# Conditional low-rank and mixing kernel: tables on partitions 32 to 95, and six of eight pairs turned on TensorE

### What does this kernel compute?

```python
def reference(x, itok_B_3_7, itok_B_0_15, L0_cond_A, L0_cond_B, L1_cond_weights):
    # x (128, 64, 1024); A (8, 1024, 16); B (8, 16, 1024); weights (16, 64, 64), all f32
    B_sel = L0_cond_B[itok_B_3_7]
    A_sel = L0_cond_A[itok_B_3_7]
    Bx = jnp.einsum('bni,bri->bnr', x, B_sel)
    x = x + jnp.einsum('bnr,bor->bno', Bx, A_sel)
    W = L1_cond_weights[itok_B_0_15]
    return x + jnp.einsum('bct,bcd->bdt', x, W)
```

### Which lines change?

Six pairs instead of four are turned on TensorE, so only pairs 6 and 7 load a turned copy. The turns of pairs 4 and 5 stand between the steps of the second quad. The W and A tables lie on partitions 32 to 95, and every pick of W takes two pieces of 32 rows instead of one of 64. The first pair is loaded in two halves; one half of the A table is loaded through ScalarE's queue after the B table has come. Four idle matmuls stand between the first turns and the first mixing. VectorE picks W for the first pair before its first copy of x_t, and the low-rank sum of the first quad stands ahead of the sums of pair 2. All stores but those of the last quad are issued by SyncE.

```diff
--- before.py
+++ after.py
@@ -19,10 +19,10 @@
 ROWS = P // QUAD
 
 
-IDLE = 31
-
-
-TURNED = 8
+IDLE = (31, 4)
+
+
+TURNED = 12
 
 
 def cond_resid_kernel(nc, x, x_turned, ids_rows, a_rows, b_cols, w_rows, out):
@@ -41,8 +41,9 @@
     quadrant = [slice(j * ROWS, (j + 1) * ROWS) for j in range(QUAD)]
 
 
+
+    middle = slice(ROWS, ROWS + C)
     PART = BANK // 2
-    a_home = [(quadrant[0], slice(0, PART)), (quadrant[2], slice(PART, BANK))]
 
     with ExitStack() as ctx:
         def sb(name, shape, dt=F32):
@@ -61,7 +62,7 @@
         ids = sb("ids", [1, 2, batches], I32)
         a_table = sb("a_table", [P, adapters, PART])
         b_table = sb("b_table", [P, adapters, K, R])
-        w_table = sb("w_table", [C, mixes, C])
+        w_table = sb("w_table", [P, mixes, C])
         idle_rows = sb("idle_rows", [P, P], mybir.dt.bfloat16)
         unread = sb("unread", [1, 1])
 
@@ -91,6 +92,7 @@
         parity_ready = sem("parity_ready")
         idle_ready = sem("idle_ready")
         a_loaded, b_loaded, w_loaded = sem("a_loaded"), sem("b_loaded"), sem("w_loaded")
+        x_first = [sem(f"x_first{h}") for h in range(H)]
         x_loaded = [sem(f"x_loaded{p}") for p in range(pairs)]
         xt_loaded = [sem(f"xt_loaded{p}") for p in range(turned_pairs, pairs)]
         a_picked, b_picked, w_picked = sem("a_picked"), sem("b_picked"), sem("w_picked")
@@ -120,6 +122,12 @@
             to = out[PAIR * p:PAIR * (p + 1), :, h * BANK:(h + 1) * BANK].rearrange("b c t -> c b t")
             return eng.dma_start(to, y[rows_of[h], PAIR * p:PAIR * (p + 1), :])
 
+        def load_a(eng, part):
+
+            eng.dma_start(a_table[quadrant[1 + part]],
+                          a_rows[:, :, :, part * PART:(part + 1) * PART].rearrange("r h a t -> (r h) a t")
+                          ).then_inc(a_loaded, 16)
+
         @block.sync
         def _(sp):
             def load(p):
@@ -131,13 +139,14 @@
                 sp.dma_start(x_t_direct[:, p - turned_pairs].rearrange("t (h n) c -> t h n c", h=H), x_turned[:, at]
                              ).then_inc(xt_loaded[p - turned_pairs], 16)
 
-            load(0)
-            sp.dma_start(w_table[:], w_rows).then_inc(w_loaded, 16)
+            for h in range(H):
+                cols = slice(h * BANK, (h + 1) * BANK)
+                sp.dma_start(x_pair[:, 0, cols], x[0:PAIR, :, cols].rearrange("b c t -> (b c) t")
+                             ).then_inc(x_first[h], 16)
+            sp.dma_start(w_table[middle], w_rows).then_inc(w_loaded, 16)
             sp.dma_start(b_table[:], b_cols).then_inc(b_loaded, 16)
             load(1)
-            for home, cols in a_home:
-                sp.dma_start(a_table[home], a_rows[:, :, :, cols].rearrange("r h a t -> (r h) a t")
-                             ).then_inc(a_loaded, 16)
+            load_a(sp, 0)
             for p in range(2, pairs):
                 if p >= turned_pairs:
                     load_turned(p)
@@ -146,6 +155,8 @@
                 sp.wait_ge(y_by_act, p + 1)
                 sp.wait_ge(y_by_dve, p + 1)
                 store(sp, p, 0).then_inc(stored_low, 16)
+                if p < pairs - PAIR:
+                    store(sp, p, 1).then_inc(stored_high, 16)
             sp.wait_ge(stored_low, 16 * pairs)
             sp.wait_ge(stored_high, 16 * pairs)
 
@@ -162,15 +173,14 @@
                                         ALU.max, ALU.min).then_inc(ids_ready, 1)
             pool.wait_ge(ids_ready, 2)
             adapter_of = loaded_ids(pool, 0, adapters)
-
-            pool.wait_ge(a_loaded, 16 * len(a_home))
-            for q in range(quads):
-                for j in range(QUAD):
-                    for home, cols in a_home:
-                        last = nc.gpsimd.tensor_copy(
-                            a_sel[quadrant[j], q, cols].rearrange("k (n t) -> k n t", n=1),
-                            a_table[home, bass.ds(adapter_of[QUAD * q + j], 1), :])
-                last.then_inc(a_picked, 1)
+            pool.wait_ge(a_loaded, 32)
+            for j in range(batches):
+                for part in range(2):
+                    last = nc.gpsimd.tensor_copy(
+                        a_sel[quadrant[j % QUAD], j // QUAD, part * PART:(part + 1) * PART].rearrange("q (n t) -> q n t", n=1),
+                        a_table[quadrant[1 + part], bass.ds(adapter_of[j], 1), :])
+                if j % QUAD == QUAD - 1:
+                    last.then_inc(a_picked, 1)
 
         @block.scalar
         def _(act):
@@ -204,6 +214,7 @@
             adapter_of = loaded_ids(act, 0, adapters)
             copy_xt(0)
             act.wait_ge(b_loaded, 16)
+            load_a(act, 1)
             pick_b(0)
             pick_b(1)
             copy_xt(1)
@@ -214,13 +225,17 @@
             copy_xt(3)
             pick_b(5)
             for q in range(quads):
+                if q >= 1:
+                    for p in range(PAIR * (q + 1), min(PAIR * (q + 2), turned_pairs)):
+                        copy_xt(p)
                 copy_y(q, 0)
                 copy_y(q, 2)
-                store_high(2 * q)
                 if q == 0:
                     pick_b(6)
                     pick_b(7)
-                store_high(2 * q + 1)
+                if q == quads - 1:
+                    store_high(2 * q)
+                    store_high(2 * q + 1)
 
         @block.vector
         def _(dve):
@@ -237,10 +252,11 @@
             def pick_w(p):
 
                 for b in range(PAIR):
-                    last = nc.vector.tensor_tensor(
-                        w_mix[rows_of[b], p, :].rearrange("q (n d) -> q n d", n=1),
-                        w_table[:, bass.ds(mix_of[PAIR * p + b], 1), :],
-                        identity[0:C, 0:C].rearrange("q (n d) -> q n d", n=1), ALU.add)
+                    for part in range(C // ROWS):
+                        last = nc.vector.tensor_tensor(
+                            w_mix[quadrant[PAIR * b + part], p, :].rearrange("q (n d) -> q n d", n=1),
+                            w_table[quadrant[1 + part], bass.ds(mix_of[PAIR * p + b], 1), :],
+                            identity[quadrant[1 + part], middle].rearrange("q (n d) -> q n d", n=1), ALU.add)
                 last.then_inc(w_picked, 1)
 
             def copy_xt(p):
@@ -268,18 +284,19 @@
                 dve.wait_ge(out_summed, q + 1)
                 nc.vector.tensor_copy(y[:, QUAD * q + j, :], ps_out[:, j, :]).then_inc(y_by_dve, 1)
 
-            copy_xt(0)
             dve.wait_ge(w_loaded, 16)
             pick_w(0)
+            copy_xt(0)
             pick_w(1)
+            pick_w(2)
             copy_xt(1)
-            pick_w(2)
             pick_w(3)
             copy_bxt(0)
             copy_bx(0)
             copy_xt(2)
             dve.wait_ge(parity_ready, 1)
             copy_v(0)
+            pick_w(4)
             copy_y(0, 1)
             copy_y(0, 3)
             copy_xt(3)
@@ -288,10 +305,16 @@
                 if q > 1:
                     copy_y(q - 1, 3)
                 copy_bx(q)
+                coming = range(PAIR * (q + 1), min(PAIR * (q + 2), turned_pairs))
+                if len(coming):
+                    copy_xt(coming[0])
                 copy_v(q)
+                if len(coming) > 1:
+                    copy_xt(coming[1])
                 if q + 1 < quads:
-                    pick_w(PAIR * (q + 1))
-                    pick_w(PAIR * (q + 1) + 1)
+                    pick_w(PAIR * q + 3)
+                if q + 2 < quads:
+                    pick_w(PAIR * q + 4)
                 copy_y(q, 1)
             copy_y(quads - 1, 3)
 
@@ -299,7 +322,7 @@
         def _(pe):
             def turn_x(p, h):
 
-                pe.wait_ge(x_loaded[p], 16)
+                pe.wait_ge(x_loaded[p] if p else x_first[h], 16)
                 if p >= 1:
                     pe.wait_ge(xt_copied[h], p)
                 for n in range(KH):
@@ -308,14 +331,15 @@
                                                identity[:])
                 last.then_inc(xt_turned[h], 1)
 
-            def sum_bx(p):
-
-                if p >= turned_pairs:
-                    pe.wait_ge(xt_loaded[p - turned_pairs], 16)
-                pe.wait_ge(b_picked, p + 1)
-                if p % PAIR == 0 and p >= PAIR:
-                    pe.wait_ge(bxt_copied, p // PAIR)
-                for k in range(K):
+            def sum_bx(p, chunks=range(K)):
+
+                if chunks[0] == 0:
+                    if p >= turned_pairs:
+                        pe.wait_ge(xt_loaded[p - turned_pairs], 16)
+                    pe.wait_ge(b_picked, p + 1)
+                    if p % PAIR == 0 and p >= PAIR:
+                        pe.wait_ge(bxt_copied, p // PAIR)
+                for k in chunks:
                     if p < turned_pairs and k % KH == 0:
                         pe.wait_ge(xt_copied[k // KH], p + 1)
                     chunk = x_t[:, p, k, :] if p < turned_pairs else x_t_direct[:, p - turned_pairs, k, :]
@@ -323,7 +347,8 @@
```

(33 more changed lines are left out.)

### Where does the old version spend its time?

One profiled execution on the slowest core, in us unless ns is written; L12 is line 12 of the kernel. 1 busy time (PEld: TensorE's weight loads), 2 busy tenths in 40 slices (PEclk: granted clock), 3 DMA queues, 4 the chain that ended last, 5 costly groups with the idle time before them and its releaser, 6 DMA issues.

```text
span 46.0 us, 1034 instructions; the slowest of 8 cores (43.8 to 46.0 us)
## 1 busy us (share of the span) xinstructions
PE 31.2 (68%) x367; PEld 16.3 (35%) x367; DVE 17.0 (37%) x44; ACT 11.5 (25%) x30; POOL 13.8 (30%) x40
## 2 busy tenths in 40 slices
PE   1998039359999959995599994999969964000000
PEld 1996039020592647631333632336324220000000
DVE  0600000560006956329522599425592224600000
ACT  0930003540009170637700017000170004400000
POOL 3240000000006989889889883000000000000000
PEclk9999999999999999999999999999999999975555
DMA  0199999899999999699999999999954998269960
GB/s 0 25 264 335 157 196 388 291 192 233 189 264 410 406 410 314 125 214 267 388 392 371 340 395 399 394 322 328 264 192 103 182 290 294 80 144 212 274 257 25
DMA packets 4808, 11.87 MB, mean 258 GB/s; under 512 B 514, under 2 KB 1026, under 8 KB 4802
## 3 DMA queue, kind: packets, MB, share of 16 engines
q1 hardware_dynamic: 3648, 9.70, 72.3%
q10 hardware_dynamic: 1154, 2.10, 14.7%
HBM read 7.60 MB, written 4.19 MB: 256 GB/s over the span
## 4 chain that ended last, share of the span: by engine, by line
PE 52%; DVE 13%; DMA 12%; issue 3%; ACT 2%; DVEq 2%
PE ps_out L359 18%; DMA x_pair<-x 12%; PE ps_out L368 10%; PE ps_xt L307 10%; PE ps_bx L324 7%; DVE y L269 6%; PE ps_sv L336 5%; DVE w_mix L240 4%; ACT y L196 2%; PE ps_sv L345 2%; DVE x_t L249 2%; DVEq L47 1%; DVE bx_t L254 1%; DVEq L240 1%; DVE v L263 1%
## 5 line engine op out<-in xcount | busy, mean ns | idle before, releaser
L170 POOL COPY a_sel<-a_table 32x256 f32 x32 | 12.6, 393 | 12.1 <-DMA a_table<-a_rows 10.7
L359 PE MATMUL ps_out<-x_pair,w_mix 64*64 64x512 f32 x64 | 9.6, 672 | 2.2 <-DVE w_mix L240 1.2
L196 ACT COPY y<-ps_out 128x512 f32<-128x512 f32 x8 | 4.3, 589 | 14.2 <-PE ps_out L368 14.2
L307 PE MATMUL ps_xt<-identity,x_pair 128*128 128x128 f32 x32 | 6.0, 334 | 2.1 <-DMA x_pair<-x 2.1
L269 DVE COPY y<-ps_out 128x512 f32<-128x512 f32 x8 | 5.3, 686 | 3.5 <-PE ps_out L368 3.4
L249 DVE COPY x_t<-ps_xt 128x512 f32<-128x512 f32 x4 | 2.8, 688 | 10.4 <-PE ps_xt L307 10.4
L307 PEld LDWEIGHTS ps_xt<-identity,x_pair 128*128 128x128 f32 x32 | 4.6, 175 | 3.8 <-issue 3.7
L191 ACT COPY x_t<-ps_xt 128x512 f32<-128x512 f32 x4 | 2.3, 586 | 11.6 <-PE ps_xt L307 11.6
L240 DVE TENSOR_TENSOR w_mix<-w_table,identity 64x64 f32<-64x64 f32 x16 | 4.8, 298 | 0.2
L368 PE MATMUL ps_out<-a_sel,v 32*64 32x512 f32 x64 | 4.5, 613 | 0.4 <-DVE v L263 0.4
L375 PE MATMUL ps_bx<-idle_rows 128*128 128x128 bf16 x31 | 3.5, 310 | 1.0 <-DVE idle_rows L227 1.0
(11 more groups left out here) (16 smaller groups left out, 8.4 us busy)
## 6 DMA issues: line engine op xcount, KB each, us to landing
x_pair<-x SPq DMA_DIRECT2D x8, 512.0 KB, 12.1
x_t_direct<-x_turned SPq DMA_DIRECT2D x4, 512.0 KB, 17.1
out<-y SPq DMA_DIRECT2D x8, 256.0 KB, 5.3
out<-y ACTq DMA_DIRECT2D x8, 256.0 KB, 5.5
b_table<-b_cols SPq DMA_DIRECT2D x1, 512.0 KB, 6.9
a_table<-a_rows SPq DMA_DIRECT2D x2, 256.0 KB, 9.7
w_table<-w_rows SPq DMA_DIRECT2D x1, 256.0 KB, 6.5
ids_raw<-ids_rows ACTq DMA_DIRECT2D x1, 0.1 KB
```

The source lines that it names most:

```text
L170: last = nc.gpsimd.tensor_copy(a_sel[quadrant[j], q, cols].rearrange("k (n t) -> k n t", n=1), a_table[home, bass.ds(adapter_of[QUAD * q + ...
L196: nc.scalar.copy(y[:, QUAD * q + j, :], ps_out[:, j, :]).then_inc(y_by_act, 1)
L307: last = nc.tensor.transpose(ps_xt[:, h, n * P:(n + 1) * P], x_pair[:, p, k * P:(k + 1) * P], identity[:])
L359: nc.tensor.matmul(ps_out[rows_of[h], PAIR * i + b, :], w_mix[rows_of[b], p, :], x_pair[rows_of[b], p, h * BANK:(h + 1) * BANK], start=Tru ...
```

### How fast was the old version?

| what | value |
|---|---|
| median of 3 runs | 47.7 us (47.54 to 48.42) |
| the profiled execution's own time | 47.87 us |
| its span, slowest core (core 1) | 46.0 us (all cores 43.8 to 46.0) |
| TensorE matmuls busy | 31.2 us, 68% of the span |
| VectorE, ScalarE, GpSimd busy | 17.0, 11.5, 13.8 us |
| moved by DMA | 11.87 MB, mean 258 GB/s |
| chain that ended last | TensorE 52%, VectorE 13%, DMA 12% |

### What did the forecast say?

The prediction took the time to end where TensorE's work ends: 47.7 + 2.3 (turns) - 1.4 (head) - 0.6 (earlier low-rank sum) + 0.6 (wait for y) = 48.6 us, range 46.8 to 49.8.

### Faster or slower?

The kernel now needs 19.7% more time.

The changed kernel takes 57.13 us (median of 4 runs, 56.74 to 58.62) against 48.06 us for the kernel before. The ratio is 1.197, 95% interval 1.181 to 1.213: slower by a fifth. Some executions were slower with one die at a lower clock: ratios and comparisons of single runs leave them out, medians over several runs include them, and the profile of the kernel after with the late half of A put back is of such an execution (52.14 us).

What follows compares the result with a forecast made beforehand.

Steps and rivals of the forecast that it cites:

- a way in which the loads might come sooner: Head: 1 MB less traffic and half of the A table on another queue bring three pairs 2 us sooner; about 46.9 us.
- a gained clock in the head: First mixing on TensorE: 0.9 us more recovered if TensorE keeps its pace; it took 1.98 us, the next 1.09.
- The term for the head, minus 1.4 us: Start, first mixing: 0.7 us of the w_mix wait and 0.9 us of pace recovered, part lost again; counted 1.4 us.
- part of the gain would be lost to a load: Head: core 6 waits 2.01 us for the third pair until 14.63 us, and later loads come not much sooner.
- The wait for y: Second quad: eight picks and one more x_t copy stand between v and the copy of y; adds 0.6 us.
- Turning two more pairs: TensorE: four more groups of four transposes at 0.58 us each, on a queue that hardly waits; adds 2.3 us.
- the earlier low-rank sum: First quad: low-rank sum ahead of the sums of pair 2 takes about 0.6 us off the 1.10 us x_t wait.
- The megabyte of loads: x_turned loads of the two newly turned pairs, 1 MB, disappear; no matmul waited for them, so no gain counted.

### Why was the prediction wrong?

The forecast was 48.6 us with a range to 49.8, and 57.13 us was measured. Slower was its likelier direction, but what made most of the loss was not among its terms.

**The main cause: half of the A table lands 6 us late.** The diff moves the load of one half of the A table behind ScalarE's wait for the B table. It is issued at 8.92 us instead of 3.6 us, when SyncE has already queued almost all of x, and lands at 20.4 us; in the kernel before both halves had landed by about 14 us. So 5.3 of the 6.4 us are the later issue, and about one is a slower landing (11.46 us against 10.3). GpSimd can't pick from half a table, and TensorE waits 5.5 us for its first picks. That line alone, put into the kernel before, made it 57.29 us (one run); taken out of the kernel after, it brought the time down to 51.5 and 51.8 us. This is the step that failed: the prediction gave the line no cost, and looked at it only for a gain, as a way in which the loads might come sooner. The slack that it should have compared was in the trace of the kernel before:

```profile
14.08 13.91 POOL L170 COPY a_sel<-a_table 32x256 f32 x32 [10.74 <-DMA a_table<-a_rows]
```

GpSimd's picks start at 14.08 us, a quad of picks takes about 3.5 us (13.91 us for four quads), and the first low-rank sum started at 19.30 us. So the A table may land at most 1.7 us later, and an issue 5.3 us later overruns that even if the load then lands as fast as before.

The Trainium skill, "DMA: Bandwidth & Descriptors", section "Issuing engines are not separate DMA queues", says that transfers from different issuing engines run on the same 16 DMA engines and interleave, and that several issuers save only the time of issuing. The trace agrees: those engines were busy all the time while the half was under way (a share of 0.99 from 8.92 to 20.38 us), and its 256 KB took 11.46 us. Issued first on the same ScalarE queue, it let GpSimd start at 12.8 to 15.7 us, and the kernel took 52.72 us.

**The low clock after the wait added to it.** TensorE was empty from 19 to 24 us, and then ran at a granted clock of 0.50, the 1.2 GHz level, up to 29 us in the kernel after. The low-rank sum took 2.02 us instead of 1.13. The distance from the first low-rank sum to the second was 10.11 us, against 8.76 us with the late half put back: 1.35 us more, on top of 4.41 us of later start. In the kernel before with the late half alone, the low clock held from 24 to 36 us on the slowest core, and this distance grew from 6.97 to 10.42 us with no work added: 3.45 us on top of 4.98 us. Why it lasted longer there is not shown. The prediction counted a gained clock in the head but never a lost one. Of this the Trainium skill, "TensorE: Matmul & The Clock Gate", section "What's actually happening", says that an idle array falls to half its clock and returns to the full one after sustained work. The rows agree: the granted clock fell to 0.50 in the wait, and came back after 5 us of matmuls in the one kernel and after 12 us in the other.

**The term for the head, minus 1.4 us, was not there.** The prediction expected the first mixing earlier, since W is picked before the first copy of x_t, and read the gain from core 1 of the kernel before, where the first mixing started at 9.72 us. That core was not typical. Over the eight cores the first mixing started at 7.85 us before, at 8.23 us in the changed kernel, and at 7.87 us in it with the late half, the tables and the picks undone; VectorE's first pick of W began at 7.27, 7.19 and 7.28 us (medians). In both changed kernels VectorE waits on every core for the W table to land, 4.76 us on the slowest core of the changed kernel, so an earlier place in VectorE's order gains nothing. At the start of the first fold, which has the same work ahead of it in all three, both changed kernels are 0.5 us behind (16.41 and 16.42 us against 15.93). The first low-rank sum starts 0.2 us earlier only because 0.57 us of sums was moved behind it. The prediction said that part of the gain would be lost to a load; all of it was. The split load of the first pair, the order of the picks and the four idle matmuls were not tried one by one.

**The wait for y was under-sized.** The prediction put it at 0.6 us. W picked in 32-row pieces costs as much per piece as a 64-row one (0.21 us, or about 0.41 us beside GpSimd's copies), so twice as many stand between v and the copy of y that the next mixing needs. In the changed kernel the longest such wait is 1.4 to 1.5 us, up from 0.4 to 0.7; in the kernel before, 32-row picks alone raised it to 2.15 us on one core and the time to 52.22 us, ratio 1.094. Where the tables lie cost nothing that shows: with the tables on partitions 32 to 95 as well it was 51.1 us. In the changed kernel, with the late half already undone, putting picks and tables back brought 51.5 and 51.8 us to 49.8 and 50.2 us, 1.6 us less. That this is less than the 3 to 4 us in the kernel before may be because part of the cost hides behind the added turns; no run shows it.

**The turns and the new order came near their size.** Turning two more pairs was put at 2.3 us and the earlier low-rank sum at minus 0.6 us, 1.7 us together. In the rows the four groups of turns take 2.2 us, and the wait for x_t falls from 1.10 to 0.66 us, by 0.44. With the other two parts undone the distances between the low-rank sums grow by 1.43 + 0.38 = 1.8 us, and the time is 50.4 us, 1.059 times that of before. The megabyte of loads that the turns save gave nothing: no matmul waited for those loads.

So of the nine microseconds about 5.4 go when the late half goes, about 1.6 more when picks and tables go, and some two are the turns and the head. The parts do not simply add. The late half alone makes the kernel before as slow as the whole change does (57.29 us against 57.13): its first low-rank sum starts as late (23.68 us against 23.42), and its low clock lasts longer. With 32-row picks the kernel before lost some 4 us on its slowest core, more than the 1.10 + 0.40 us by which the distances between the low-rank sums grew in the median over the cores. The trace shows part of the rest: the picks of the head made TensorE wait for the copy of bx_t on seven of eight cores (0.24 to 1.80 us, against one core and 0.47 us before), and on the slowest core a granted clock of 0.50 followed from 18 to 22 us, so that its first low-rank sum started at 22.17 us. How much of the 4 us this makes stays open.

### What carries over to other kernels?

Before a load is moved to another queue or behind a wait, compare its landing with the slack of the engine that consumes it; here the slack was 1.7 us, and the landing moved by 6. The load that a chain of picks starts from goes ahead of bulk loads that nobody waits for yet. A wait in the middle of TensorE's work can cost more than its length: here later starts of 4.4 and 5.0 us were followed by another 1.35 and 3.45 us, in which slow matmuls did the same work. Small instructions on VectorE were paid by their number: splitting a pick by rows doubled its cost, and it hurt where a copy that frees PSUM stood behind it. A gain read from one core is checked on the others first.

### What did the runs show of the hardware that was not expected?

- A transfer of 256 KB, issued on a second queue while the first had megabytes queued, took 11.2 and 11.5 us to land; the other half, issued 5.5 us earlier by SyncE in the same execution, took 9.6 us.
- After a wait of 6.8 us without a matmul the low clock lasted 12 us of nearly full work (24 to 36 us at a granted 0.50, TensorE busy 4.77 of 6 and 6.00 of 6 us), against 5 us in the changed kernel after a wait of 5.5 us.
- A two-input VectorE instruction of 64 elements per partition took 0.21 us on 32 rows and on 64 rows, and about 0.41 us while GpSimd copied from SBUF. The Trainium skill, "SBUF — State Buffer", section "SBUF: two separate sides", tells of a port pair that GpSimd and a VectorE instruction with two SBUF inputs hold in turn, for a whole instruction. A GpSimd copy here takes 0.39 us, and the doubled time is in line with that; when GpSimd was done, eight picks took 1.82 us again.
- Tables on partitions 32 to 95 instead of 0 to 63 (or 0 to 31 and 64 to 95) loaded neither faster nor slower to a degree that shows: GpSimd's picks started at 13.5 to 15.7 us against 13.5 to 14.7.
